# Attention scores in two 64-row strips of TensorE, even heads in one and odd heads in the other

## The edit

A head's stacked rows now take 62 (pass 1) or 64 (pass 2) rows instead of 126 or 128. Even heads lie in partitions 0 to 63 and odd heads in 64 to 127, and the matmuls of two units, one in each strip, are issued alternately. The bias of 128 by 128 on the diagonal is contracted over 64 rows at a time, so it is laid out 192 columns wide for a head, and each level of it takes two matmuls of a strip, of 2x128 and of 2x64 columns. Pass 1 gets three banks in turn (one is shared with the expert layer, so the first sequence has two), and pass 2 keeps two. Slots issue two units of pass 2 at every even slot, and pairs of pass 1. The DMAs that stack the operand rows and send the maxima are split by strip.

```diff
-SPREAD = P // HD
+
+STRIP = P // 2
+G = H // 2
+SPREAD = STRIP // HD
 FAR = len(PAIRS)
-S2_ROWS = P
+S2_ROWS = STRIP
 S1_ROWS = S2_ROWS - 2
+
+NEAR = P + STRIP
...
-S1_SLOTS = [1, 1, 2, 2, 0, 1, 1, 2, 2, 2, 1, 1, 0, 0, 0, 0]
-S1_LATE = [0, 0, 0, 1, 1, 1, 2, 2, 2, 2, 2, 2, 1, 0, 0, 0]
+S1_SLOTS = [2, 0, 2, 2, 0, 2, 2, 0, 2, 2, 0, 2, 0, 0, 0, 0]
+S1_LATE = [0, 0, 0, 2, 0, 2, 2, 0, 2, 2, 2, 2, 2, 0, 0, 0]
...
-        dist_sb, dist_t_sb = stage[:, E * 2 * F:E * 2 * F + P], stage[:, E * 2 * F + P:E * 2 * F + 2 * P]
+        dist_near = [stage[:, E * 2 * F + i * NEAR:E * 2 * F + (i + 1) * NEAR] for i in range(2)]
...
-        near_hi = [sb(f"near_hi{i}", [P, H, P], F32R) for i in range(2)]
-        near_lo = [sb(f"near_lo{i}", [P, H, P], F32R) for i in range(2)]
+        near_hi = [sb(f"near_hi{i}", [P, G, NEAR], F32R) for i in range(2)]
+        near_lo = [sb(f"near_lo{i}", [P, G, NEAR], F32R) for i in range(2)]
 
         qk_rows = sb("qk_rows", [P, 2 * RING, H, N], BF16)
-        qs, ks = [qk_rows[:, i] for i in range(RING)], [qk_rows[:, RING + i] for i in range(RING)]
+        qs, ks = [qk_rows[:, i, 0:G] for i in range(RING)], [qk_rows[:, RING + i, 0:G] for i in range(RING)]
...
-        psS1, psS2, psO, psD, psA = bank[5:7], bank[0:3], bank[3], bank[4], bank[7]
+        psS1, psS2, psO, psD, psA = bank[5:7] + bank[2:3], bank[0:2], bank[3], bank[4], bank[7]
         psY = bank[2:4]
+
+        def s1_bank(b, i):
+
+            return psS1[(16 * (b - 1) + i) % 3 if b else i % 2]
...
+            for strip in range(2):
+                at = slice(strip * STRIP, (strip + 1) * STRIP)
+                sp.dma_start(dist_near[0][at, 0:P], dist[STRIP:P, :]).then_inc(rope_landed, 16)
+                sp.dma_start(dist_near[0][at, P:NEAR], dist[0:STRIP, 0:STRIP]).then_inc(rope_landed, 16)
+                sp.dma_start(dist_near[1][at, 0:P], dist_t[0:STRIP, :]).then_inc(rope_landed, 16)
+                sp.dma_start(dist_near[1][at, P:NEAR], dist_t[STRIP:P, STRIP:P]).then_inc(rope_landed, 16)
...
-                    sp.dma_start(dst[t::SPREAD, :, :], lev[:, level, s, :]).then_inc(stack_landed[b % RING], 16)
+                    for strip in range(2):
+                        sp.dma_start(dst[strip * STRIP + t:(strip + 1) * STRIP:SPREAD, :, :], lev[strip::2, level, s, :]
+                                     ).then_inc(stack_landed[b % RING], 16)
...
-                act.dma_start(qs[b % RING][S1_ROWS + level:S1_ROWS + level + 1, :, :], ml[:, level, :]).then_inc(mrow_landed, 16)
+                for strip in range(2):
+                    at = strip * STRIP + S1_ROWS + level
+                    act.dma_start(qs[b % RING][at:at + 1, :, :], ml[strip::2, level, :]).then_inc(mrow_landed, 16)
...
             def attention_exp(b, j):
-                hp, kt, g = j // 2, j % 2, 4 * b + j // 4
+
+                kt, g = j // 2 % 2, 4 * b + j // 4
                 act.wait_ge(s2_full, b * 16 + j + 1)
                 if j % 4 == 0 and g >= RING:
                     act.wait_ge(pv_full, g - RING + 1)
-                nc.scalar.activation(probs[:, g % RING, kt, 2 * (hp % 2):2 * (hp % 2) + 2, :],
-                                     psS2[(b * 16 + j) % 3][:, :].rearrange("p (h n) -> p h n", h=2), exp).then_inc(exp_done, 1)
+                nc.scalar.activation(probs[:, g % RING, kt, j % 2::2, :],
+                                     psS2[j % 2][:, :].rearrange("p (h n) -> p h n", h=2), exp).then_inc(exp_done, 1)
...
-                    nc.scalar.activation(idn_r[:, :], idn[:, :], copy).then_inc(idn_r_done, 1)
+                    for at in (slice(0, STRIP), slice(STRIP, P)):
+                        nc.scalar.activation(idn_r[at, STRIP:P], idn[at, at], copy).then_inc(idn_r_done, 1)
...
-                qt, hp = i // 8, i % 8
+
+                qt, h = i // 8, i % 8 // 2 * 4 + i % 2
                 dve.wait_ge(s1_full, b * 16 + i + 1)
                 if i == 0 and b:
                     dve.wait_ge(mT_full, b)
-                nc.vector.tensor_reduce(nm[:, qt, 2 * hp:2 * hp + 2], psS1[i % 2][:, :].rearrange("p (h n) -> p h n", h=2),
+                nc.vector.tensor_reduce(nm[:, qt, h:h + 3:2], s1_bank(b, i)[:, :].rearrange("p (h n) -> p h n", h=2),
...
+            def near(o, i, c, col):
+
+
+                for parts in (near_hi, near_lo):
+                    for half in range(2):
+                        w = slice(half * P, P + half * STRIP)
+
+                        to = STRIP * ((half == 0) == (i == 1))
+                        at = col + (STRIP if half and i else 0)
+                        for strip in range(2):
+                            rows = slice(strip * STRIP, (strip + 1) * STRIP)
+                            m = nc.tensor.matmul(o[strip][:, :].rearrange("p (h n) -> p h n", h=2)[:, :, at:at + P // (1 + half)],
+                                                 idn_r[rows, to:to + P], parts[i][rows, 2 * c:2 * c + 2, w],
+                                                 start=False, stop=(half == 1 and parts is near_lo))
+                            if half == 1 and parts is near_lo:
+                                m.then_inc((s1_full, s2_full)[i], 1)
+
             def scores_1(b, i):
-                qt, hp = i // 8, i % 8
+
+                qt, c = i // 8, i % 8 // 2
                 if i == 0:
-                    pe.wait_ge(stack_landed[b % RING], (b // RING + 1) * 16 * 2 * len(PAIRS))
+                    pe.wait_ge(stack_landed[b % RING], (b // RING + 1) * 16 * 4 * len(PAIRS))
                     if b:
                         pe.wait_ge(ml_done, b)
                 if i == 0 and b == 0:
-                    pe.wait_ge(rows_landed, 16 * 5 * RING)
-                    pe.wait_ge(near_done, H)
-                    pe.wait_ge(idn_r_done, 1)
+                    pe.wait_ge(rows_landed, 16 * 10 * RING)
+                    pe.wait_ge(near_done, G)
+                    pe.wait_ge(idn_r_done, 4)
                 if i >= 2:
-                    pe.wait_ge(max_found, b * 16 + i - 1)
-                o = psS1[i % 2]
-                for j in range(2):
-                    h = 2 * hp + j
-                    nc.tensor.matmul(o[:, j * N:(j + 1) * N], qs[b % RING][0:S1_ROWS, h, qt * P:(qt + 1) * P],
-                                     ks[b % RING][0:S1_ROWS, h, :], start=(j == 0), stop=False)
-                o = o[:, :].rearrange("p (h n) -> p h n", h=2)[:, :, qt * P:(qt + 1) * P]
-                nc.tensor.matmul(o, idn_r[:, :], near_hi[0][:, 2 * hp:2 * hp + 2, :], start=False, stop=False)
-                nc.tensor.matmul(o, idn_r[:, :], near_lo[0][:, 2 * hp:2 * hp + 2, :], start=False, stop=True).then_inc(s1_full, 1)
+                    pe.wait_ge(max_found, b * 16 + i - (1 if b else 0))
+                o = [s1_bank(b, i + strip) for strip in range(2)]
+                for a in range(2):
+                    for strip in range(2):
+                        rows = slice(strip * STRIP, strip * STRIP + S1_ROWS)
+                        nc.tensor.matmul(o[strip][:, a * N:(a + 1) * N], qs[b % RING][rows, 2 * c + a, qt * P:(qt + 1) * P],
+                                         ks[b % RING][rows, 2 * c + a, :], start=(a == 0), stop=False)
+                near(o, 0, c, qt * P)
...
             def scores_2(b, j):
-                hp, kt, n = j // 2, j % 2, b * 16 + j
+
+                c, kt, n = j // 4, j // 2 % 2, b * 16 + j
                 if j == 0:
-                    pe.wait_ge(mrow_landed, b * 32 + 32)
+                    pe.wait_ge(mrow_landed, b * 64 + 64)
                     if b == 0:
-                        pe.wait_ge(near_done, 2 * H)
+                        pe.wait_ge(near_done, 2 * G)
                         pe.wait_ge(y_copied, NB[0])
-                if n >= 3:
-                    pe.wait_ge(exp_done, n - 2)
-                o = psS2[n % 3]
+                if n >= 2:
+                    pe.wait_ge(exp_done, n)
+                o = psS2
                 for a in range(2):
-                    h = 2 * hp + a
-                    nc.tensor.matmul(o[:, a * N:(a + 1) * N], ks[b % RING][0:S2_ROWS, h, kt * P:(kt + 1) * P],
-                                     qs[b % RING][0:S2_ROWS, h, :], start=(a == 0), stop=False)
-                o = o[:, :].rearrange("p (h n) -> p h n", h=2)[:, :, kt * P:(kt + 1) * P]
-                nc.tensor.matmul(o, idn_r[:, :], near_hi[1][:, 2 * hp:2 * hp + 2, :], start=False, stop=False)
-                nc.tensor.matmul(o, idn_r[:, :], near_lo[1][:, 2 * hp:2 * hp + 2, :], start=False, stop=True).then_inc(s2_full, 1)
+                    for strip in range(2):
+                        rows = slice(strip * STRIP, strip * STRIP + S2_ROWS)
+                        nc.tensor.matmul(o[strip][:, a * N:(a + 1) * N], ks[b % RING][rows, 2 * c + a, kt * P:(kt + 1) * P],
+                                         qs[b % RING][rows, 2 * c + a, :], start=(a == 0), stop=False)
+                near(o, 1, c, kt * P)
...
                 for s in range(16):
-                    scores_2(b, s)
```

(73 more changed lines are left out.)

7 lines of the change are left out of this document (3 added, 4 removed).

## The program it belongs to

```python
x = x + 0.5 * ffn(layernorm(x))
# attention, q and k rotated (rope)
attn = einsum('bhqd,bhkd->bhqk', q, k) * SCALE
diff = minimum(pos[None, :] - pos[:, None], 0)
attn = attn + diff * slopes[:, None, None] * MAX_BIAS
w = softmax(attn, axis=-1)
out = einsum('bhqk,bhkd->bhqd', w, v)
x = x + out @ proj_w.T + proj_b
x = x + 0.5 * ffn(layernorm(x))
```

## The kernel as it stood

| | before |
|---|---|
| time, median of 3 runs | 500.19 us (498.39 to 500.91) |
| the profiled execution: its time, its span | 497.46 us, 495.6 us |
| PE busy, PE weight loads busy | 435.3 us (88%), 364.7 us (74%) |
| DVE, ACT, POOL busy | 318.3 us (64%), 249.1 us (50%), 237.2 us (48%) |
| granted clock of TensorE, mean | 0.978 |
| chain that ended last | PE 61%, DVE 7%, issue 6%, ACT 5%, POOL 4% |
| attention loop | from about 185 us to about 375 us of the span |

### Profiler output for the unedited kernel

How to read it: one execution, slowest core, us unless ns; L and a number is a source line. 1 busy time by engine, 2 the same in 40 slices (tenths; PEclk the granted TensorE clock), 3 DMA queues, 4 the chain that set the end, 5 groups by cost and what they waited for, 6 DMA issues and landing times.

```text
span 495.6 us, 10906 instructions
## 1 busy us (share of the span) xinstructions
PE 435.3 (88%) x3447; PEld 364.7 (74%) x3447; DVE 318.3 (64%) x935; ACT 249.1 (50%) x585; POOL 237.2 (48%) x321
## 2 busy tenths in 40 slices
PE   1999989989888885998989898989788999999990
PEld 1878878888888763676767676767557988888880
DVE  3767869768656565285868686857436675544772
ACT  4745644454434544445565646464664554554541
POOL 7467796555442314044435353514244568643341
PEclk9999999989999999799999999999998999999996
DMA  8971121223220101121211111110022123223522
GB/s 234 290 127 55 49 76 46 76 61 92 74 71 23 52 22 44 43 65 34 56 53 53 52 54 35 49 35 23 14 87 60 58 63 113 59 59 95 159 74 79
DMA packets 50633, 35.51 MB, mean 72 GB/s; under 512 B 5754, under 2 KB 47706, under 8 KB 50538
## 3 DMA queue, kind: packets, MB, share of 16 engines
q1 hardware_dynamic: 45140, 23.90, 19.5%
q0 software_dynamic: 4784, 10.54, 6.2%
q10 hardware_dynamic: 656, 0.40, 0.3%
HBM read 15.37 MB, written 13.01 MB: 57 GB/s over the span
## 4 chain that ended last, share of the span: by engine, by line
PE 61%; DVE 7%; issue 6%; ACT 5%; POOL 4%; DMA 1%; ACTq 1%; POOLq 0%; DVEq 0%; SPq 0%
PE bank L1485 7%; PE bank L1582 6%; PE bank L1478 5%; PE bank L1606 5%; PE bank L1621 5%; PE bank L1467 4%; PE bank L1468 4%; PE bank L1469 4%; PE bank L1585 3%; PE bank L1586 3%; PE bank L1609 2%; PE bank L1610 2%; POOL yp L538 2%; PE bank L1457 2%; DVE nm L1260 2%
## 5 line engine op out<-in xcount | busy, mean ns | idle before, releaser
L538 POOL DMA_INDIRECT yp<-scr,dest x77 | 76.5, 994 | 91.0 <-ACT scr L768 64.0
L1260 DVE TENSOR_REDUCE nm<-bank 128x2 f32<-128x512 f32 x128 | 83.7, 685 | 42.0 <-PE bank L1586 40.5
L875 ACT ACTIVATE stage<-bank 128x512 f32<-128x512 f32 x128 | 75.2, 596 | 66.8 <-PE bank L1610 65.9
L1485 PE MATMUL bank<-wd,scr 128*128 (+1 forms) x462 | 64.9, 277 | 1.3 <-ACT scr L761 1.3
L1467 PE MATMUL bank<-wu,xbT 128*128 x154 | 62.5, 406 | 2.1 <-DVE xbT L1126 1.8
L1134 DVE COPY scr<-bank 128x256 f32<-128x256 f32 x77 | 32.5, 422 | 47.9 <-PE bank L1478 46.6
L1485 PEld LDWEIGHTS bank<-wd,scr 128*128 128x128 f32 (+1 forms) x462 | 60.7, 192 | 1.8 <-issue 1.7
L1582 PE MATMUL bank<-qk_rows 126*128 126x256 bf16 x256 | 50.3, 278 | 5.5 <-DVE nm L1260 5.5
L781 ACT ACTIVATE scr<-bank 128x352 f32<-128x352 f32 x77 | 35.7, 464 | 33.4 <-PE bank L1469 32.9
L1606 PE MATMUL bank<-qk_rows 128*128 128x256 bf16 x256 | 50.0, 277 | 2.4 <-DMA qk_rows<-wd 1.9
L1469 PE MATMUL bank<-wu,xbT 128*128 x154 | 50.7, 329 | 0.0
(11 more groups left out here) (218 smaller groups left out, 952.8 us busy)
## 6 DMA issues: line engine op xcount, KB each, us to landing
qk_rows<-lev SPq DMA_DIRECT2D x96, 64.0 KB
scr<-xs SPq DMA_DIRECT2D x77, 64.5 KB
stage<-yp SPq DMA_DIRECT2D x8, 256.0 KB, 4.0
scr<-yp SPq DMA_DIRECT2D x6, 256.0 KB, 3.1
stage<-in_w SPq DMA_DIRECT2D x8, 176.0 KB, 3.9
stage<-in_v SPq DMA_DIRECT2D x8, 176.0 KB, 5.7
xs<-qk_rows SPq DMA_DIRECT2D x3, 451.5 KB, 10.0
yp<-scr,dest POOLq DMA_INDIRECT x77
```

The lines of the kernel that those rows point to most:

```text
L538: nc.gpsimd.indirect_dma_start(out=yp[PHASE[n]][:, :], out_offset=bass.IndirectOffsetOnAxis(ap=dest[:, n:n + 1], axis=0), in_=ysb[:, n % Y ...
L875: nc.scalar.activation(probs[:, g % RING, kt, 2 * (hp % 2):2 * (hp % 2) + 2, :], psS2[(b * 16 + j) % 3][:, :].rearrange("p (h n) -> p h n" ...
L1260: nc.vector.tensor_reduce(nm[:, qt, 2 * hp:2 * hp + 2], psS1[i % 2][:, :].rearrange("p (h n) -> p h n", h=2), AX.X, ALU.max, negate=True). ...
L1485: i = nc.tensor.matmul(ph[n % len(ph)][:, 3 * P:4 * P], hTs[0:w, n % 2, k * P:(k + 1) * P], wd[0:w, bass.ds(experts[n], 1), k, :].rearrang ...
```

## Timing with the edit

Run time went up by 9.5%.

The changed kernel takes 546.45 us (median of 10 runs, 545.25 to 549.11) against 499.29 us for the kernel before (10 runs): ratio 1.0948, 95% interval 1.0923 to 1.0972. It is 47 us slower.

What follows compares the result with a forecast made beforehand. The prediction took TensorE to bound attention: pairs of score units save 4.3 us a sequence, some 2.5 goes to idle waits, about 1.5 stays, 12 us in all, giving 488 us, range 475 to 517.

Steps and rivals of the forecast that it cites:

- the sum: TensorE in attention: 4.3 us a sequence saved, some 2.5 idle; about 1.5 stays, 12 us in all, forecast 488 us.
- The saving of a pair of units: Scores on TensorE: a pair in two strips takes 0.67 us instead of 0.94, saving 0.27 a pair, 4.3 a sequence.
- The rival: Score pairs: float32 bias loads queue or narrow matmuls cost as much; pair 0.9 to 1.1 us, about 512 us; slower 0.4.
- The wait for two exponentials: Pass 2 fills both banks, next pair waits about 1.3 us; 0.5 to 0.8 idle in four slots, some 2.5 a sequence.
- The saving of 4.3: Score pairs on TensorE: 0.27 us less for each pair, 4.3 us a sequence, before idle time is taken off.
- busy throughout: Attention: TensorE sets the pace, busy for all 19.00 of 19 us, beside 15.01 of VectorE and 9.43 of ScalarE.
- the slower side: The strips overlap badly, nothing is saved and the two-bank wait remains: about 512 us; chance of slower 0.4.

## Review

### Why the prediction was wrong

The prediction said 488 us, faster with a chance of 0.5, in a range of 475 to 517; the kernel took 546.45.

**The main cause of the 47 us is that the change doubles the number of small DMAs on two queues, and it stands nowhere in the prediction.** SyncE issues 24 stacking DMAs a sequence instead of 12, most of them at 0.60 us each and 0.04 between, whether one carries 64 KB or 32, and they lie between the rotation of q and k and pass 1 of that sequence. ScalarE issues four sends of maxima instead of two, 0.63 us each for 0.51 to 0.53, in the middle of its exponentials. With one stacking DMA for each pair of parts (timed with the heads scrambled) the kernel took 530.07 us; with one send for both strips as well, 510.5: 36 of the 47 us. (The stacking or the sends are called mended below where they have one DMA again.) The kernel before with nothing but its stacking DMAs split took 528.1 us for 499.75. Each of the two hid part of the other: the stacking mended alone gives 16.4 us, the sends mended alone 7.9 (538.53), both 36.0. The time between the first and the last transpose of the maxima (the two marks) falls from 220.2 us to 213.8 with the stacking mended, to 219.2 with the sends mended (in an execution 4.9 us above its median), and to 195.9 with both (186.0 before the change). The kernels with one stacking DMA price the issues but compute the scores of mixed-up heads; an order of the heads that is right with twelve DMAs wasn't tried. The diff showed both loops over strips; the sum had only matmuls and banks in it. The step that failed is the sum of what the change adds: the prediction counted the operations of the engine that bound the kernel, put the added DMAs at nothing without a reason, and so took it for granted that what was off the path stayed off it. The stacking had about 3 us to spare: in one sequence of the kernel before, the last of twelve issues ended at 274.07 us of the span and its rows were wanted at 279.00, and landing takes about 2 us. Twelve issues more, 7.7 us at 0.64, couldn't fit.

**The saving of a pair of units was forecast rightly.** The forecast was that two units in two strips would cost 0.67 us for 0.94; they cost 0.63 at full clock when a pair follows a pair. What the sum had nothing for is the way between strips and full array, about 2 us a sequence (below). The Trainium skill says in TensorEngine Tiling (Array Packing), under Key Properties, that different tiles can execute weight loads and matmuls in parallel; the trace agrees, with 12 weight loads and matmuls in 0.63 us. The rival, that the eight float32 loads would queue or that the 128-column float32r matmul would cost as much as the wide one, didn't happen: at 0.12 us each the loads alone would be 0.96.

**The wait for two exponentials was forecast too large, and it wasn't the limit.** It was put at 2.5 us a sequence. The changed kernel waits 10.9 us for exponentials over seven sequences, 1.6 a sequence; with both DMAs mended it is 6.8, 1.0 a sequence, beside 7.4 for maxima (none and 1.4 before), so 1.8 us a sequence more for the two together. Giving pass 2 three banks and pass 1 two moved the wait from one to the other and left the time 1.9 us longer. The saving of 4.3 less these 2.5 is 1.8, and the prediction went on with 1.5; that is 2 us of the total. It also took TensorE for busy throughout from the one stretch of ten in the loop where it was: over the ten it was busy for 16.8 us of 19.

**The clock was missing.** The sum reckoned at full clock throughout. In the kernel before the clock stood at 0.98 between the marks. With TensorE waiting more it fell to 0.85, and at the lower level, 1.2 GHz, a pair takes 1.29 us, more than the 0.94 of two units at full clock before. 25 matmuls a sequence that nobody reads, put into the idle stretches, made the kernel with one stacking DMA 14.2 us faster (530.07 to 515.86). So part of what the doubled DMAs cost comes through the clock; the shares can't be added, since shorter waits also bring the clock back.

**What keeps the kernel with both DMAs mended at 510.5 us, 10.6 above before,** isn't settled to the microsecond. The parts that the traces show, a sequence: 16 pairs of scores save 0.31 us each, 5.0 in all; TensorE idles 36.6 of 196.0 us instead of 19.5 of 186.0, 2.4 more; the mean clock is 0.90 for 0.98, which on 28 us is 2.2; and the ways between the strips and the full array cost about 2, from nothing to 0.4 us a place (last section). That sums to 1.6 us lost a sequence, where the marks show 1.4. The last two terms are estimates and were not taken away one at a time; filler matmuls, which raised the clock only to 0.92, gave 4.5 us (506.05).

The weight given to the slower side (0.4, at about 512 us) rested on strips that overlap badly, and they overlap well; the time fell outside the range because of costs that it didn't name.

### What to carry to other kernels

When a layout is split in two, count the DMAs that fill it, queue by queue: a DMA of half the size took its queue as long as a whole one here, and a chain that had 3 us to spare doesn't hold twelve issues more. Prefer an order of rows or heads in which one DMA fills both halves. When taking one of two doubled costs away gives little, take away both before calling either harmless; and where TensorE is made faster than what feeds it, price its work at the lower clock too.

### What the runs showed of the hardware

Issuing was priced by the DMA and not by its bytes: on SyncE mostly 0.60 us and 0.04 between, for 32 KB and for 64 KB (15.84 us for 24, 7.64 for 12; 13.87 for the 24 of the kernel before with split DMAs).

A move between strips of 64 rows and the full array costs time around some kinds of work and not around others. Timelines of PE with both DMAs mended, and of before: the last bias matmuls of a score unit, four transposes, and the next unit; in the first also a group of sixteen matmuls with the values.

```profile
262.90 0.39 PE L1611 MATMUL bank<-near_lo,idn_r 64*128 64x256 f32 x4
263.23 0.66 PE L1683 MATMUL bank<-idn,scr 128*128 128x128 f32 x4
263.82 0.39 PE L1658 MATMUL bank<-qk_rows 64*128 64x256 bf16 x4
...
264.87 0.40 PE L1611 MATMUL bank<-near_lo,idn_r 64*128 64x256 f32 x4
265.20 1.05 PE L1671 MATMUL bank<-stage,vaug 128*9 128x256 f32 x16
266.18 0.39 PE L1658 MATMUL bank<-qk_rows 64*128 64x256 bf16 x4
```
```profile
285.86 0.28 PE L1586 MATMUL bank<-near_lo,idn_r 128*128 128x256 f32 x1
285.98 0.60 PE L1633 MATMUL bank<-idn,scr 128*128 128x128 f32 x4
286.41 0.38 PE L1606 MATMUL bank<-qk_rows 128*128 128x256 bf16 x2
```

The four transposes and the way into them take 0.92 us (262.90 to 263.82) in the one and 0.55 (285.86 to 286.41) in the other; 0.12 of the difference is the longer last part of a pair (0.24 for 0.12), so 0.25 is left. The other kinds of work between score units, taken the same way at full clock and without their waits, give 0.1 to 0.4 us each. But the sixteen matmuls with the values cost nothing more: 1.31 us (264.87 to 266.18) less 0.24, against 1.20 less 0.12 in the kernel before (358.66 to 359.86). Over a sequence it adds up to about 2 us, an estimate from these differences. The Trainium skill says in TensorEngine Tiling (Array Packing), Key Properties, that changing the tiling mode drains TensorE. The transposes agree with it, by 0.25 us; around the sixteen no cost of it shows, and why is open.

The granted clock fell to its lower level although no single wait of TensorE was long. With both DMAs mended the waits ahead of the fall at about 255.2 us were 1.34 and 0.96 us, with a pair and two transposes between them; in the kernel before, waits of 1.00 and 0.49 us at the same place of a sequence (ahead of 350.64 and 352.47) left the clock at its upper level.
